# A scan step three slots later, and the first pair of an attention copied in three pieces behind six unused products, in a kernel of six layers

## The chip, the cores and the metric

The kernel runs on all eight cores of one Trainium2 chip, in one launch. Each core computes all tokens of one of two batch elements up to the last layer, and of that layer a quarter of the outputs; the cores do not wait for each other. Times are device microseconds (us) of the slowest core. A core has TensorE (PE, matrix products into PSUM; PEld are its weight loads), VectorE (DVE), ScalarE (ACT), GpSimd (POOL) and SyncE (SP); SP, ACT and POOL each have a queue from which they issue DMAs. An engine works through its instructions in order and waits for others on semaphores. PE's clock is granted at one of two levels, 2.4 GHz (1.00 in the rows) and 1.2 GHz (0.50).

## The reference

`x` is (2, 128, 64, 64). Two hybrid layers of a neighbourhood attention and a state-space scan over 4096 tokens, then attention, experts, a second attention and a long filter, each added to the residual. Cut to the two parts that the change touches:

```python
# layer 1: selective scan over the 4096 tokens, 256 channels x 16 states
dbl = einsum('bld,ed->ble', xc, x_proj_w)            # 8 rows for dt, 16 for B, 16 for C
delta = softplus(dt @ dt_proj_w + dt_proj_b)
h = exp(delta * A) * h + delta * B * xc              # for each state
y = sum over states of h * C + xc * D

# layer 3: causal attention, 8 heads of 16, on normalized tokens t
q, k, v = split(_ln_t(t) @ w_attn)
att = softmax(where(causal, q @ k.T / sqrt(16), -inf))
t = t + (att @ v) @ w_proj
```

## The kernel before

Channels lie on the 128 partitions, tokens (4096 columns) along the free dimension. The stages follow each other; each is made of blocks, and at the end of a block all engines meet, SP clears the block's semaphores (line 118), and the next block begins.

**The scan** (`selective_scan`, line 2280) goes through 8 passes of 512 tokens. A pass has 16 states, and a state has two halves of channels, so 32 slots. For each slot ACT makes a decay (line 2538) and DVE scans (line 2651); at most three decays are ahead of the scan. For each state POOL makes the drive (line 2606), PE spreads the row of C over the partitions (line 2443), DVE weighs h by it (line 2661; for the states 4, 6, 10 and 13 POOL does so, line 2589), and PE sums the weighed states (line 2472). Into these slots the order `AT` puts the steps that prepare the next pass, each in its own engine's queue: `rows` (PE projects the 40 rows, line 2427, slot 0), `copy_rows` (ACT casts them and copies them, lines 2508 and 2510, slot 8), `low_rows` (DVE subtracts the cast from the product, line 2632), `dt` (PE multiplies the 8 rows for the step size, line 2434, after both), then `mag` on ACT (lines 2516 and 2517, slots 14 and 15) and the softplus behind it. PE takes a slot's steps after the sum of that state; the product of the rows and that of the step size lie in the same PSUM bank, so `dt` waits for `low_rows`.

**The last attention** has two blocks. `split_qkv` (line 459) normalizes the tokens, and projects queries and keys, all of the queries first: 16 products of 512 columns (line 490), cast by ACT (line 507), the rest that the cast loses subtracted by DVE (line 514). The values follow (line 500), copied by DVE (line 522). POOL clears the first pair's tiles (`clear_feed`). `attention_pairs` (line 539) then takes the heads in four pairs. For the first pair SP copies the rows of each head from the projected tiles into the pair's tiles, first a quarter of the columns and then the other three (`feed_first`, line 629), 12 copies each. POOL stores the projected tiles to DRAM (line 595), from which SP loads the later pairs (lines 617 to 620). For each tile of 128 queries PE makes products with the keys (`maximum`, line 724), DVE reduces each to its maximum (line 830); the maxima are transposed, cast, and placed by SP as extra rows of the queries (line 637), so that the scores (line 696) come out with the maximum taken off. ACT exponentiates (line 814) and PE weighs the values (line 747). PE's order is written out: 22 tiles of maxima first, then two scores and up to five tiles in two steps.

Of the kernel before, what the change touches and what calls it, by code (L numbers as in the profile page):

```python
# [440 lines left out]
def attention_l3(nc, k, dram, X):  # L441
# [4 lines left out]
    with ExitStack() as c:  # L446
# [3 lines left out]
        q0_buf, k0_buf = m.sb("l3_q0", [P, T], F32R), [m.sb(f"l3_k0{u}", [P, T], F32R) for u in range(2)]  # L450

        parts = [[m.sb(f"l3_part{side}{n}", [P, T], F32R) for n in range(2)] for side in range(2)]
        with ExitStack() as c2:
            XN = Memory(nc, c2).sb("l3_xn", [P, TOK])
            split_qkv(nc, k, "l3p", X, XN, w, v_all, q0_buf, k0_buf, parts)
        attention_pairs(nc, k, "l3s", 1.0 / D3 ** 0.5, v_all, q0_buf, k0_buf, parts, qk_dram, ctx_dram, dram["c_heads"], X, w_out)


def split_qkv(nc, k, tag, X, XN, w, v_all, q0_buf, k0_buf, part):

    with ExitStack() as c:
# [7 lines left out]
        sides = [(b, side) for b in range(BATCH) for side in range(2)]  # L469

        def columns(g):
            return slice(g % NB * CH, (g % NB + 1) * CH)

        @block.gpsimd
        def _(pool):
# [3 lines left out]
            clear_feed(pool, q0_buf, k0_buf, cleared)  # L479

        @block.tensor
        def _(pe):
            pe.wait_ge(k["l3_loaded"], 32)
            for g in range(len(sides) * NB):
                b, side = sides[g // NB]
                if side == 0:
                    pe.wait_ge(normed, b * NB + g % NB + 1)
                if g >= R:
                    pe.wait_ge(low, g - R + 1)
                pe.matmul(ps[:, g % R, :], w[:, side * P:(side + 1) * P],  # L490
                          XN[:, b * T + g % NB * CH:b * T + (g % NB + 1) * CH], start=True, stop=True).then_inc(ready, 1)
            for g in range(BATCH * NB):

                if g < R:
                    pe.wait_ge(low, len(sides) * NB - R + g + 1)
# [5 lines left out]
                mm.then_inc(v_ready, 1)  # L501

        @block.scalar
        def _(act):
            for g in range(len(sides) * NB):
                act.wait_ge(ready, g + 1)
                act.activation(part[g // NB % 2][0][:, columns(g)], ps[:, g % R, :], ACT.Copy).then_inc(high, 1)

        @block.vector
        def _(dve):  # L510
            for g in range(len(sides) * NB):
                dve.wait_ge(high, g + 1)
                hi, lo = part[g // NB % 2]
# [12 lines left out]
def clear_feed(pool, q, kk, cleared):  # L526

    count = 0
    for tile, row in ((q, None), (kk[0], 32), (kk[1], HB + 32)):
        pool.memset(tile[:, :].bitcast(F32), 0.0).then_inc(cleared, 1)  # L530
        count += 1
        if row is not None:
            pool.wait_ge(cleared, count)
            pool.memset(tile[row:row + 32, :].bitcast(F32), 1.0).then_inc(cleared, 1)
# [2243 lines left out]
```

## Time and profile before

| | us |
|---|---|
| median of 3 runs | 2724.88 |
| lowest, highest | 2722.69, 2730.05 |
| the profiled execution | 2705.98 |
| its span, first to last instruction, core 5 | 2704.2 |
| spans of the other cores | 2681.7 to 2700.7 |
| PE, DVE, ACT, POOL busy on core 5 | 2330.2, 1985.0, 1499.2, 824.5 |

The profile is of one execution. A row of busy time gives a stretch, its length, the busy us of each engine with its instructions, PE's granted clock, the busy share of the DMA engines and what they moved in GB/s. A row of a timeline gives start, length, engine, line, operation and tiles, how many instructions are merged, and in brackets how long the engine was idle before and what ended that. Tile names are the program's, without buffer numbers (`l_q`, `l_k` and `l_part` are the tiles of the last attention's queries, keys and projected rows).

### The profile page before, as it was taken

What the parts mean: (1) busy time and instruction counts of PE and PEld (TensorE: products, weight loads), DVE (VectorE), ACT (ScalarE), POOL (GpSimd) and SP (SyncE); (2) the same over time, 40 slices, a digit from 0 to 9 for tenths busy, and PEclk for the clock granted to TensorE, in tenths of its full rate; (3) what the DMA queues carried; (4) which work ended last, traced back from release to release, by engine and by line L of the source; (5) the groups of instructions that cost most, each with busy time, mean ns of one, the idle gap of its engine ahead of it and who ended that gap; (6) DMA issues with size and microseconds to landing.
All of it is one profiled execution on the core that took longest, in us unless ns stands there. A gap on an engine that the chain in (4) does not pass through costs nothing. (4 is left out here: it accounts for less than half of the span.)

```text
span 2704.2 us, 38942 instructions; the slowest of 8 cores (2681.7 to 2704.2 us)
## 1 busy us (share of the span) xinstructions
PE 2330.2 (86%) x13169; PEld 1248.6 (46%) x13169; DVE 1985.0 (73%) x3774; ACT 1499.2 (55%) x2763; POOL 824.5 (30%) x610
## 2 busy tenths in 40 slices
PE   4989966778877779999889699999999999976898
PEld 3766742233333226777565333333333333323665
DVE  6767765899999977777567578788888877645443
ACT  4877853555555535667503045556666676633664
POOL 2223231988888860000346110000000000021542
PEclk9999986999999999999889579999999999987999
DMA  3000001222222200000000610000000000125551
GB/s 111 2 2 2 2 16 42 79 79 79 81 93 86 79 23 1 1 1 1 9 1 1 172 38 21 6 26 34 8 25 35 5 3 5 33 94 158 165 160 57
DMA packets 60312, 124.06 MB, mean 46 GB/s; under 512 B 10876, under 2 KB 38884, under 8 KB 54436
## 3 DMA queue, kind: packets, MB, share of 16 engines
q1 hardware_dynamic: 59396, 110.89, 13.7%
q0 software_dynamic: 720, 10.68, 1.0%
q8 instruction: 107, 1.75, 0.3%
q14 instruction: 89, 0.73, 0.1%
HBM read 94.87 MB, written 23.27 MB: 44 GB/s over the span
## 5 line engine op out<-in xcount | busy, mean ns | idle before, releaser
L830 DVE TENSOR_REDUCE l3s_part_max<-l3s_max_ps 128x1 f32<-128x512 f32 (+3 forms) x1152 | 674.4, 640 | 186.2 <-PE l3s_max_ps L724 123.3
L814 ACT ACTIVATE l3s_weights<-l3s_exp_ps 128x1024 f32<-128x1024 f32 (+1 forms) x576 | 517.8, 952 | 373.7 <-PE l3s_exp_ps L696 231.4
L2472 PE MATMUL ss_y_ps<-ss_hc,ident 128*128 128x512 f32 x512 | 264.8, 644 | 76.9 <-POOL ss_hc L2589 33.0
L2606 POOL TENSOR_TENSOR ss_drive<-ss_dx,ss_b_row 128x1024 f32<-128x1024 f32 x128 | 313.4, 2467 | 47.3 <-DVE ss_h L2651 45.6
L2651 DVE TENSOR_TENSOR_SCAN ss_h<-ss_decay,ss_state,ss_drive 128x512 f32<-128x512 f32 x256 | 312.6, 1266 | 0.0
L747 PE MATMUL l3s_out_ps<-l3s_weights,l_v_all 128*32 128x512 f32 (+3 forms) x2304 | 302.7, 588 | 0.0
L2538 ACT ACTIVATE ss_decay<-ss_delta,mb_a 128x512 f32<-128x512 f32 x256 | 174.9, 689 | 204.9 <-DVE ss_h L2651 204.8
L602 POOL TENSOR_TENSOR l_part<-l_q,l_k 128x512 f32<-128x512 f32 x8 | 10.2, 1271 | 838.5 <-DMA l_k<-l_ctx 838.5
L724 PE MATMUL l3s_max_ps<-l_k,l_q 48*128 48x512 f32 (+3 forms) x576 | 199.9, 503 | 42.6 <-DMA l_k<-l_part 21.5
L724 PE MATMUL l3s_max_ps<-l_part 48*128 48x512 f32 (+3 forms) x576 | 182.8, 461 | 16.4 <-DVE l3s_part_max L830 11.2
L2472 PEld LDWEIGHTS ss_y_ps<-ss_hc,ident 128*128 128x128 f32 x512 | 98.4, 201 | 193.7 <-issue 76.1
L724 PEld LDWEIGHTS l3s_max_ps<-l_k,l_q 48*128 48x128 f32 x576 | 88.5, 201 | 204.6 <-DVE l3s_part_max L830 158.9
L2096 ACT ACTIVATE na_prob<-na_neg,na_low 128x330 f32<-128x330 f32 x256 | 143.7, 562 | 62.7 <-DVE na_low L2152 62.7
L2152 DVE CUSTOM_DVE_ANT_0 na_neg<-na_s_ps,na_table 128x330 f32<-128x330 f32 x256 | 113.0, 499 | 68.0 <-PE na_s_ps L2024 67.8
L724 PEld LDWEIGHTS l3s_max_ps<-l_part 48*128 48x128 f32 x576 | 78.4, 185 | 181.6 <-DVE l3s_part_max L830 156.8
L1834 DVE TENSOR_TENSOR lf_w_low<-lf_w_ps,lf_w_high 128x512 bf16<-128x512 f32 x128 | 86.3, 690 | 96.1 <-ACT lf_w_high L1822 96.1
L1751 PE MATMUL lf_w_ps<-lf_toep,lf_u 128*128 128x512 f32 x384 | 130.7, 455 | 13.5 <-DMA lf_u<-stu_u_freq 10.4
L1072 DVE CUSTOM_DVE_ANT_0 l2s_prob<-l2s_score_ps,l2s_zero 128x512 f32<-128x512 f32 (+2 forms) x144 | 92.7, 647 | 55.7 <-PE l2s_score_ps L974 39.4
L1037 ACT ACTIVATE l2s_high<-l2s_turned_ps 128x512 fp32r<-128x512 f32 (+2 forms) x144 | 80.7, 560 | 89.5 <-PE l2s_out_ps L1001 84.2
L1736 POOL TENSOR_TENSOR lf_toep<-stu_toep_raw,lf_toep 128x544 fp32r<-128x544 f32 x64 | 86.8, 1358 | 136.3 <-ACT lf_toep L1807 136.0
L974 PE MATMUL l2s_score_ps<-l_k,l_q 128*128 128x512 f32 (+3 forms) x432 | 120.5, 406 | 3.3 <-POOL l2s_ones L1058 2.8
L2661 DVE TENSOR_TENSOR ss_hc<-ss_h,ss_c_ps 128x1024 f32<-128x1024 f32 x96 | 115.4, 1202 | 3.8 <-issue 1.7
(371 smaller groups left out, 4525.4 us busy)
## 6 DMA issues: line engine op xcount, KB each, us to landing
ss_b_row<-ss_rows_dram SPq DMA_DIRECT2D x32, 1024.0 KB, 4.8
stu_toep_raw<-stu_spectra SPq DMA_DIRECT2D x128, 136.0 KB, 3.2
ss_c_row<-ss_rows_dram SPq DMA_DIRECT2D x32, 256.0 KB, 4.9
l_qk<-l_part POOLq DMA_DIRECT2D x4, 2048.0 KB
stu_u_freq<-ot_u_hat SPq DMA_DIRECT2D x32, 256.0 KB, 4.2
lf_u<-stu_u_freq SPq DMA_DIRECT2D x32, 256.0 KB, 3.5
l_ctx<-l3s_out SPq DMA_DIRECT2D x128, 34.0 KB
l_part<-l_qk SPq DMA_DIRECT2D x32, 128.0 KB
```

Source lines behind the costliest of these rows:

```text
L724: mm = pe.matmul(max_ps[:, g % M_RING, 0:width], q[p % 2][r:r + QROWS, (SB * s + t) * P:(SB * s + t + 1) * P], kk[p % 2][u][r:r + QROWS, c ...
L747: mm = pe.matmul(out_ps[r:r + 32, q0:CH], v_all[:, at:at + 32], weights[:, e % PW_RING, u, q0:CH], start=(j < 2), stop=(j >= SB * s + SB - ...
L814: act.activation(weights[:, e % PW_RING, :, q0:CH], exp_ps[:, e % E_RING, :, q0:CH], ACT.Exp, scale=scale)\
L830: dve.tensor_reduce(part_max[:, u, t, ck:ck + 1], max_ps[:, g % M_RING, 0:width], AX, ALU.max).then_inc(reduced, 1)
L974: mm = pe.matmul(out, q[a][:, rows], kk[b][:, cols], start=(i == 0), stop=(i == 2), skip_group_check=True)
L1751: mm = pe.matmul(w_ps[:, g % W_BANKS, :], u[:, un, f, par, :], toep[tn][:, s % T_RING, :, late:late + OWN_R * NK], start=(un + tn == 0), s ...
L2096: act.activation(prob[:, g % PROB_RING, :], neg[:, h, :], ACT.Exp, scale=-1.0, bias=low[:, h:h + 1], accum_out=total[:, t % RING, h:h + 1] ...
L2472: mm = pe.matmul(y_ps[:, half, :], k["ident"][:, :], hc[:, g % HC_RING, half, :], start=(n == 0), stop=(n == NST - 1), skip_group_check=True)
L2538: act.activation(decay[:, s % A_RING, :], delta[:, g // NST % 2, half, :], ACT.Exp, scale=a[:, half, g % NST:g % NST + 1])\
L2606: pool.tensor_tensor(drive[:, g % U_RING, :, :], dx[:, c % 2, :, :], row, ALU.mult).then_inc(S["driven"], 1)
L2651: dve.tensor_tensor_scan(h[:, g % H_RING, half, :], decay[:, s % A_RING, :], drive[:, g % U_RING, half, :], state[:, g % NST, half:half + ...
L2661: dve.tensor_tensor(hc[:, g % HC_RING, :, :], h[:, g % H_RING, :, :], row, ALU.mult).then_inc(S["weighed"], 1)
```

## The change

In the scan the order alone changes. In the last attention, the projection takes queries and keys of a column chunk one after the other; the first pair's rows are copied in three pieces, a first and a second quarter of the columns inside the projection block (by SP, and half of the second piece by ACT), and the second half of the columns by POOL at the start of the next block, ahead of its stores. Both heads' keys share one tile, which is cleared by one memset of ones, by pieces. PE ends the projection block with six products whose result nobody reads. The loads of the second pair move from the first to the fourth block of scores.

```diff
 def split_qkv(nc, k, tag, X, XN, w, v_all, q0_buf, k0_buf, part, fed_first):
+        PIECES = (slice(0, T // FEEDS), slice(T // FEEDS, 2 * T // FEEDS), slice(2 * T // FEEDS, T))
+
+        def feed_rows(eng, u, piece):
+            at = PIECES[piece]
+            eng.wait_ge(cleared, CLEARS * (piece + 1))
+            eng.wait_ge(low, 2 * (at.stop // CH))
+            for n in range(3):
+                dst = slice(u * HB + n * D3, u * HB + (n + 1) * D3)
+                for tile, side, which in ((q0_buf, 0, n // 2), (k0_buf, 1, n % 2)):
+                    eng.dma_start(tile[dst, at].bitcast(F32), part[side][which][u * D3:(u + 1) * D3, at].bitcast(F32))\
+                       .then_inc(fed_first[piece], 16)
 
         def columns(g):
-            return slice(g % NB * CH, (g % NB + 1) * CH)
+            return slice(g // 2 * CH, (g // 2 + 1) * CH)
...
+            for piece in PIECES:
+                clear_feed(pool, q0_buf, k0_buf, piece, cleared)
+
+        @block.sync
+        def _(sp):
+            for u in range(2):
+                feed_rows(sp, u, 0)
+            feed_rows(sp, 0, 1)
...
                 mm.then_inc(v_ready, 1)
+            pe.wait_ge(v_copied, NB - R + 1)
+            for _ in range(WARM):
+                pe.matmul(ps[:, 0, :], k["ident"][:, :], XN[:, 0:CH], start=True, stop=True)
...
+            feed_rows(act, 1, 1)
...
+CLEARS = 2
+WARM = 6
+def clear_feed(pool, q, kk, at, cleared):
+    pool.memset(q[:, at].bitcast(F32), 0.0).then_inc(cleared, 1)
+    pool.memset(kk[:, at].bitcast(F32), 1.0).then_inc(cleared, 1)
...
 def attention_pairs(...):
             pool.memset(hidden[:, :], NEG).then_inc(hidden_made, 1)
+            for u in range(2):
+                for n in range(3):
+                    dst, at = slice(u * HB + n * D3, u * HB + (n + 1) * D3), slice(2 * T // FEEDS, T)
+                    for tile, side, part in ((q[0], 0, n // 2), (kk[0], 1, n % 2)):
+                        pool.dma_start(tile[dst, at].bitcast(F32), qk_parts[side][part][u * D3:(u + 1) * D3, at].bitcast(F32)).then_inc(half_loaded, 16)
+            pool.wait_ge(half_loaded, 192)
             for n in range(4):
...
-            for go in range(2):
-                feed_first(go)
             place(0)
...
-                if B == 0:
+                late = 3 if B < NSB else 0
+                if B == late:
                     sp.wait_ge(parts_stored, 64)
-                    sp.wait_ge(cleared, 5)
-                if B % NSB < FEEDS and B // NSB + 1 < NP3:
-                    feed(B // NSB + 1, B % NSB)
+                    sp.wait_ge(cleared, CLEARS)
+                if 0 <= B % NSB - late < FEEDS and B // NSB + 1 < NP3:
+                    feed(B // NSB + 1, B % NSB - late)
...
-            pe.wait_ge(hidden_made, 1)
             fed = set()
...
                         if p == 0:
-                            pe.wait_ge(loaded[0][min(quarter, 1)], 192)
+                            if quarter < 2:
+                                pe.wait_ge(loaded[0][quarter], 192)
+                            else:
+                                pe.wait_ge(half_loaded, 192)
...
-AT = {"rows": 0, "copy_rows": 8, "low_rows": 6, "dt": 6, "mag": (15, 14), "em": 16, "log": 19,
+AT = {"rows": 0, "copy_rows": 8, "low_rows": 9, "dt": 8, "mag": (15, 14), "em": 16, "log": 19,
```

## Rows read from the trace of the kernel before

**Rows 1.** Busy time by stretch, core 5: length, PE, PEld, DVE, ACT, POOL; clock, DMA.

```profile
1489.60:1498.80 9.20, 0.00 (x0) 0.00 (x0) 0.00 (x0) 0.00 (x0) 0.16 (x1) 0.57 0.70 107
1515.20:1525.20 10.00, 0.01 (x2) 0.01 (x2) 1.73 (x5) 0.00 (x0) 0.00 (x0) 0.50 0.82 97
1525.20:1540.50 15.30, 14.46 (x33) 6.99 (x33) 12.30 (x23) 0.00 (x0) 1.59 (x3) 0.50 0.94 345
1540.50:1585.00 44.50, 43.07 (x175) 17.27 (x176) 26.89 (x52) 16.63 (x20) 17.48 (x5) 0.50 0.15 49
```

**Rows 2.** Timeline of PE, 1466 to 1545 us: projections, then maxima.

```profile
1466.29 13.90 PE L490 MATMUL l3p_ps<-l_xn,l_w 128*128 128x512 f32 x32
1480.02 7.31 PE L500 MATMUL l3p_ps<-l_w,l_xn 128*128 128x128 f32 x64
1498.84 0.47 PE L724 MATMUL l3s_max_ps<-l_k,l_q 48*128 48x128 f32 x2 [11.51 <-DMA l_k<-l_part]
1525.19 1.22 PE L724 MATMUL l3s_max_ps<-l_k,l_q 48*128 48x512 f32 x3 [9.99 <-DMA l_k<-l_part]
```

**Rows 3.** Timeline of DVE and SP, 1466 to 1490 us, the end of the projections.

```profile
1468.81 3.29 DVE L514 TENSOR_TENSOR l_part<-l3p_ps,l_part 128x512 fp32r<-128x512 f32 x5
1481.46 6.79 DVE L522 COPY l_v_all<-l3p_ps 128x128 f32<-128x128 f32 x32
1489.56 0.67 SPq L629 DMA_DIRECT2D l_q<-l_part  x1
```

**Rows 4.** Timeline of DVE, 1498 to 1528 us: the reductions of the maxima.

```profile
1500.76 0.76 DVE L830 TENSOR_REDUCE l3s_part_max<-l3s_max_ps 128x1 f32<-128x256 f32 x2 [0.69 <-PE l3s_max_ps L730]
...
1526.02 2.48 DVE L830 TENSOR_REDUCE l3s_part_max<-l3s_max_ps 128x1 f32<-128x512 f32 x4 [8.99 <-PE l3s_max_ps L724]
```

**Rows 5.** Timeline of SP and POOL, 1497 to 1527 us: issues of copies and stores.

```profile
1497.03 0.57 SPq L629 DMA_DIRECT2D l_q<-l_part  x1
1508.75 3.64 SPq L629 DMA_DIRECT2D l_k<-l_part  x1
1525.45 1.59 POOL L595 DMA_DIRECT2D l_qk<-l_part  x3 [25.66 <-DMA l_k<-l_part]
```

**Rows 6.** Waits, scan stage: waiting line, releaser, us in total, times, longest.

```profile
DVE mb_dbl L2632 <- ACT ss_rows L2510: 21.9, 7, 3.4
```

**Rows 7.** Timeline of DVE, second scan pass, 560 to 584 us.

```profile
560.76 0.69 DVE L2632 TENSOR_TENSOR mb_dbl<-ss_work_ps,mb_dbl 40x512 fp32r<-40x512 f32 x1 [3.38 <-ACT ss_rows L2510]
...
577.76 1.28 DVE L2651 TENSOR_TENSOR_SCAN ss_h<-ss_decay,ss_state,ss_drive 128x512 f32<-128x512 f32 x1
...
582.38 2.45 DVE L2651 TENSOR_TENSOR_SCAN ss_h<-ss_decay,ss_state,ss_drive 128x512 f32<-128x512 f32 x2
```

**Rows 8.** Timeline of PE and POOL in the same pass, 559 to 570 us.

```profile
559.55 0.50 PE L2443 MATMUL ss_c_ps<-mb_dbl,mb_pick 104*128 104x512 f32 x1
568.15 1.98 PE L2434 MATMUL ss_work_ps<-ss_rows,mb_w_dt 8*128 8x512 f32 x4
567.45 2.34 POOL L2589 TENSOR_TENSOR ss_hc<-ss_h,ss_c_row 128x1024 f32<-128x1024 f32 x1 [1.13 <-DVE ss_h L2651]
```

**Rows 9.** Timeline of ACT in the same pass, 570 to 584 us.

```profile
570.39 0.67 ACT L2516 ACTIVATE ss_mag<-ss_work_ps,mb_cols 128x512 f32<-128x512 f32 x1
...
576.14 0.67 ACT L2538 ACTIVATE ss_decay<-ss_delta,mb_a 128x512 f32<-128x512 f32 x1
...
582.03 1.30 ACT L2538 ACTIVATE ss_decay<-ss_delta,mb_a 128x512 f32<-128x512 f32 x2
```

**Rows 10.** Busy time of 1556 to 1584 us, cores 0 and 5.

```profile
1556.00:1584.00 28.00, 24.82 (x161) 10.50 (x161) 23.15 (x44) 13.96 (x18) 4.65 (x2) 1.00 0.17 56
1556.00:1584.00 28.00, 26.93 (x111) 9.77 (x109) 16.78 (x32) 10.11 (x13) 5.70 (x2) 0.50 0.13 35
```

**Rows 11.** Span and mean granted clock of a core.

```profile
core 2: 2696.3 us, clock 0.939
```

**Rows 12.** Busy time behind the row projection of the second scan pass, core 5.

```profile
559.00:565.80 6.80, 4.99 (x12) 1.74 (x10) 5.01 (x5) 3.17 (x7) 1.83 (x1) 1.00 0.00 0
```

More of the change, by code:

```diff
@@ L483, in _ @@
             pe.wait_ge(k["l3_loaded"], 32)
-            for g in range(len(sides) * NB):
-                b, side = sides[g // NB]
+            for g in range(2 * NB):
+                side = g % 2
                 if side == 0:
-                    pe.wait_ge(normed, b * NB + g % NB + 1)
+                    pe.wait_ge(normed, g // 2 + 1)
                 if g >= R:
                     pe.wait_ge(low, g - R + 1)
-                pe.matmul(ps[:, g % R, :], w[:, side * P:(side + 1) * P],
-                          XN[:, b * T + g % NB * CH:b * T + (g % NB + 1) * CH], start=True, stop=True).then_inc(ready, 1)
+                pe.matmul(ps[:, g % R, :], w[:, side * P:(side + 1) * P], XN[:, columns(g)], start=True, stop=True).then_inc(ready, 1)
             for g in range(BATCH * NB):
                 if g < R:
-                    pe.wait_ge(low, len(sides) * NB - R + g + 1)
+                    pe.wait_ge(low, 2 * NB - R + g + 1)
                 else:
@@ L523, in _, with attention_pairs @@
                 ins.then_inc(v_copied, 1)
[L526 to L534, printed above, removed]
-            count += 1
-            pool.wait_ge(cleared, count)
-def attention_pairs(nc, k, tag, scale, v_all, q0_buf, k0_buf, qk_parts, qk_dram, ctx_dram, c_heads, X, w_out):
+CLEARS = 2
[3 more added lines that the diff above has]
+    pool.memset(kk[:, at].bitcast(F32), 1.0).then_inc(cleared, 1)
+def attention_pairs(nc, k, tag, scale, v_all, q0_buf, k0_buf, qk_parts, fed_first, qk_dram, ctx_dram, c_heads, X, w_out):
     with ExitStack() as c:
@@ L699, in score @@
                     d0 = (j - SB * s) * P
+                    if e < 2:
+                        pe.wait_ge(hidden_made, 1)
                     for u in range(2):
@@ L724, in maximum @@
                     mm = pe.matmul(max_ps[:, g % M_RING, 0:width], q[p % 2][r:r + QROWS, (SB * s + t) * P:(SB * s + t + 1) * P],
-                                   kk[p % 2][u][r:r + QROWS, ck * CH:ck * CH + width], start=True, stop=True)
+                                   kk[p % 2][r:r + QROWS, ck * CH:ck * CH + width], start=True, stop=True)
                     if ck < s:
```

41 lines of the change are left out of this document (17 added, 24 removed).

## The prediction

> **What bounds the kernel now.** The change touches two stages, so I read each by itself and not the page's means. First the busy time by stretch at the start of the last attention [rows 1], then the timeline there for TensorE (PE), VectorE (DVE) and the queues [rows 2 to 5]. For the scan I read who waited for whom, and one pass (the second of eight) engine by engine [rows 6 to 9]. Times are of core 5, the slowest.
>
> The projections of the last attention end on PE at 1487.33 (the end of the 7.31 us of value products) and on DVE at 1488.25 [rows 2, 3]. The next block's first instruction comes at 1489.56, 1.31 us later [rows 3]. From there the chain is the copies that SyncE (SP) issues: the first product of maxima waits for them until 1498.84 [rows 2]. DVE, which reduces each product, then paces PE, and both stop again: PE for 9.99 us, DVE for 8.99 us, until the second group of copies has landed at about 1525 [rows 2, 4]. PE was idle from 1487.4, and its clock fell to half (1.2 GHz) behind that gap: 0.57 on the mean to 1498.8, 0.50 in the three stretches from 1515.2 to 1585 [rows 1]. Up to 1540.5 this costs little, as DVE's reductions set the pace (12.30 us busy of 15.3, and the rest short waits). From 1540.5 the scores begin and PE is busy 43.07 of 44.5 us at 0.50: there PE at half clock is the bound [rows 1].
>
> In the scan I take DVE as the bound: its largest wait by far is one in each of seven passes, 21.9 us in all, in front of the low part of the projected rows, which waits for ScalarE (ACT) [rows 6]. In the pass read here it is idle 3.38 us, to 560.76 [rows 7].
>
> **Part 1, the last attention.** (a) Copies in the projection block. A copy of a quarter's columns is issued every 0.62 us: the first at 1489.56, the thirteenth at 1497.03 [rows 3, 5], and the product that waited for twelve ran at 1498.84. With queries and keys interleaved, two column chunks of both are split once four DVE subtractions are done. Five took 3.29 us from 1468.81 [rows 3], so SP can start near 1471.5. The clears are shorter and no longer in the way: a quarter of the 3.5 us memsets for each tile, from 1465.7 on. SP's 18 issues take 18 x 0.62 = 11.2 us, to 1483; ACT issues six more behind its last cast, where it has no other work until the scores. The added waits (SP's and ACT's for clears and subtractions) have nothing else queued behind them. The bytes are 24 copies of 64 KB, 1.6 MB; at the 107 GB/s of the stretch from 1489.6 [rows 1] that is 15 us, to about 1487. So both pieces have landed when the block ends, and what sets the start is the block's own end.
>
> (b) The six products. PE did 32 projection products in 13.90 us, 0.434 us each; each unused product is two of these, so 12 x 0.434 = 5.2 us [rows 2]. They run behind the value products, 1487.33 to 1492.5, with DVE's copies (to 1488.25) beside them. Their one added wait is for the fifth of eight value copies on DVE, past by then. They therefore set the end of the block, and the 1.31 us of block change follows: the first maximum at 1493.85 instead of 1498.84. Gain 5.0 us; without the products it would be up to 4.2 us more, the cover being the clock only.
>
> (c) The stop in the middle. The third block of maxima needs the second piece, which is long there. Gain 9.0 us, the idle time of DVE, not the 9.99 of PE, since DVE paces this stretch [rows 4].
>
> (d) The clock. It stays full over the block change, which matters in the first maxima: DVE waited 0.69 us for PE at a narrow tile, one of three such rows [rows 4], 2.0 us in all. The price is between nothing and these 2.0 us. No row shows maxima alone at full clock. I take 0.7: about a third of that run-in falls into the time for which the clock stayed full behind the last product before (1487.33 to about 1490.9, from the mean of 0.57 in the stretch that follows [rows 1]). I expect the clock to fall again in the maxima: they give PE the lightest work of this stage, each pair of products waiting for some 1.3 us of DVE. The score phase is then entered at half clock as before, and nothing is gained there.
>
> (e) The last piece, on GpSimd's (POOL) queue. Twelve issues of 128 KB ahead of the four stores of 2 MB. An issue there took 1.59/3 = 0.53 us, the slowest copy issue on SP was 3.64 us [rows 5]. At the first, transfer sets the end: 1.6 MB at 97 GB/s (the copies alone, 1515.2 to 1525.2 [rows 1]) is 16 us, to 1510; at the second, 12 x 3.64 = 44 us, to 1538. I take 1510, the row of the same queue. The first maxima that need this piece are the 41st tile, 17 tiles behind the first scores; these come at about 1526 now, and a tile takes DVE two reductions of 0.62 us [rows 4], so not before 1547: it costs nothing by either. Queued behind POOL's new wait for it are the stores, 8.4 MB at 345 GB/s [rows 1], 24 us, and the clears, 7 us: ready at about 1542 (1569 at the worst). The next pair's rows, which wait for both, are asked for behind the fourth block, in the written order after the 71st tile, past 1526 + 47 x 1.24 = 1584. SP, free of 24 copies, places the maxima earlier than before. Nothing is late next but the block end itself.
>
> Sum of part 1: 5.0 + 9.0 + 0.7 = 14.7 us.
>
> **Part 2, the scan.** The low rows go from slot 6 to 9 on DVE, the step-size product from slot 6 to 8 on PE. The DVE stall does not vanish: next in DVE's queue is the third weighing, which needs the spread row that PE makes behind the row projection, 559.55 + 0.50 = 560.05 [rows 8]. It ran behind the low rows, 560.76 + 0.7 = 561.5 [rows 7], so it comes 1.4 us earlier; the low rows then cost 0.7 us three slots on. DVE is 0.7 us ahead. On PE the step-size product now stands behind the sum of the fifth state, whose weighing is POOL's: 567.45 for 2.34 us [rows 8], now 1.4 us earlier, so done at 568.4. Four sum products (1.75 us) lie between: the step-size product starts at 570.15 instead of 568.15, and its first half (1.1 us) is there at 571.3. ACT took it at 570.39 [rows 9], so ACT is 0.9 us late from there. Its slack is just that: the scan at 577.76 uses a decay finished at 576.81, the second scan of the pair from 582.38 (start 583.55) one finished at 582.68 [rows 7, 9]. So DVE's lead of 0.7 us is gone by 577.76, and it ends 0.1 us behind. Seven passes: 0.5 us lost. Bounds: a gain of 5 us (7 x 0.7) if ACT is not late, a loss as in rival 3.
>
> **Sum.** 14.7 - 0.5 = 14 us. The profiled execution took 2705.98 us (span 2704.2, 1.8 around it): 2692 by this. The runs shown have a median 19 us above the profiled one; the stretches that I read are not a part of that difference as far as the rows tell, so I take the same 14 us from the median: 2724.9 - 14 = 2711.
>
> **The rivals.**
> 1. The clock stays full through maxima and scores. Core 0, at 1.00, did 161 products in 28 us where core 5 at 0.50 did 111 [rows 10]. The 175 products of 1540.5 to 1585 would take 175/161 x 28 = 30.4 us, 14 us less, with 1 us more in the maxima: 2696. Against it: a PE busy 97% of the time did not leave half clock on core 5 for 44 us [rows 1]. In the Trainium skill, "TensorE: Matmul & The Clock Gate", Part 1 (the HAM clock gate), half rate is the idle state and sustained activity releases the clock; by that rule the six products would keep it and this rival would hold. The trace agrees that idling lowers it, and disagrees that being busy is enough to raise it (0.50 over 44.5 us). Chance 0.10.
> 2. Only luck of the clock: the slow pair of cores regain it with the others. Six cores had 1.00 from 1556 to 1584, core 5 had 0.50 [rows 10]. Then core 2 would be the slowest, at 2696.3 [rows 11], 7.9 us under core 5: 2703. Nothing in the change aims at it, but it may fall so. Chance 0.15.
> 3. The scan turns dear, and the kernel ends slower. If PE, waiting 1.4 us longer for POOL's weighing, falls to half clock there, four sums and half of the step-size product take twice their 2.6 us, ACT is 3.5 us late and not 0.9, and DVE loses 2.75 us in each of seven passes, 19 us against 14.7 gained: 2730. It decides from 2.1 us a pass. Against it: behind the row projection PE was busy 4.99 of 6.80 us, with waits of about 1 us, and kept 1.00 [rows 12]. Chance 0.07.
> 4. The copies land late. If SP's issues in the projection block go at the pace that the larger ones had (about 2 us), the first piece is there at 1497 and the start gains only 1 to 2 us, the stop in the middle still goes: 9 to 10 us, less 0.5: 2716. For it: six of ACT's copies share the transfer with SP's. Chance 0.12.
> 5. The change does not do what it says: some other wait (the maxima's placing, under the load of the stores) takes the stop's place. 5 us are left: 2720. Chance 0.06.
>
> **How the numbers follow.** The forecast, 2711, has 0.50, its own terms putting it between 2705 and 2715. Range: I leave out part of rival 1 below, and rivals 3 and some of 5 above: 2698 to 2720. A difference of 0.3% (8.2 us) is about what a measurement of this kernel tells from none, so faster means under 2716.7: the forecast, rivals 1 and 2, and half of 4, 0.80; the same 0.17; slower 0.03.
>
> **What would show each step.** The block change some 5 us later and the first maximum some 5 us earlier than before, no waits of microseconds for copies between maxima, the clock at 1.00 over the block change and 0.50 in the stretch before the scores (1.00 there would be rival 1). The third weighing of each scan pass in the place of the low rows as the one that waits, 2.7 us, and ACT's step-size work waiting for PE. A scan stage shorter or longer by over 5 us would make part 2 wrong; a first maximum after 1497 would make part 1 wrong.

## The result, and the profile after

The changed kernel took 2696.26 us (median; 2693.26 to 2730.29) beside 2727.47 us (2722.69 to 2739.59) for the kernel before, a ratio of 0.9872 with an interval of 0.983 to 0.9913. The forecast was 2711 us in a range of 2698 to 2720: the sign held, and the gain was larger than the range allowed. The ratio leaves out executions in which one die ran over 1% longer than the other at a lower clock. A second comparison, taken apart from the first (the thirteenth experiment), gave 0.9916 (0.9887 to 0.9946), 23 us.

The stages say where the time went. Each number is the mean over the eight cores of one profiled execution of each kernel (2705.98 and 2693.26 us):

| stage | before | after | forecast |
|---|---|---|---|
| scan, first to last step | 498.5 | 487.1 | 499.0 |
| projections of the last attention, products included | 21.0 | 28.2 | 26.2 |
| last product to first maximum | 11.6 | 1.3 | 1.3 |
| first maximum to first score | 42.0 | 32.0 | 32.3 |
| first score to the 84th tile of maxima | 91.0 | 94.2 | 91.0 |
| end of the maxima to end of kernel | 330.7 | 338.6 | 330.7 |

From the first projection to the first score it is 13.1 us less (74.6 to 61.5; forecast 14.7). The scan is 11.4 us shorter where I had it 0.5 us longer. The last two rows give time back, both by TensorE's clock: 0.50 for longer on more cores in the first of them, 0.81 on one die in the second. The cores' mean span fell by 16.2 us in all (2693.5 to 2677.3); each stretch left out of the table differs by less than 3 us.

The timeline of the changed kernel at the start of the last attention, core 7, its slowest (start, length, engine, line, operation, names, shapes, count, idle before); it answers [rows 2 to 5]:

```profile
1447.88 15.55 PE L508 MATMUL l3p_ps<-l_xn,l_w 128*128 128x512 f32 x32
1463.26 8.33 PE L517 MATMUL l3p_ps<-l_w,l_xn 128*128 128x128 f32 x64
1471.42 5.32 PE L521 MATMUL l3p_ps<-l_xn,ident 128*128 128x512 f32 x12
1478.09 0.33 PE L743 MATMUL l3s_max_ps<-l_k,l_q 48*128 48x128 f32 x2 [1.35 <-PEq L118]
...
1452.98 0.67 SPq L479 DMA_DIRECT2D l_q<-l_part  x1
...
1464.39 0.57 SPq L479 DMA_DIRECT2D l_k<-l_part  x1
...
1466.65 0.60 ACTq L479 DMA_DIRECT2D l_k<-l_part  x1
...
1479.79 0.76 DVE L849 TENSOR_REDUCE l3s_part_max<-l3s_max_ps 128x1 f32<-128x256 f32 x2 [0.69 <-PE l3s_max_ps L749]
...
1496.03 2.48 DVE L849 TENSOR_REDUCE l3s_part_max<-l3s_max_ps 128x1 f32<-128x512 f32 x4
...
1478.59 0.75 POOL L615 DMA_DIRECT2D l_q<-l_part  x1 [0.34 <-issue]
...
1495.37 0.57 POOL L620 DMA_DIRECT2D l_qk<-l_part  x1 [10.78 <-DMA l_k<-l_part]
```

SP issues from 5.1 us behind the first projection to 1464.96, ACT until 1467.25. The first maximum waits for nothing but the block change, and no row of microseconds for a copy stands between the maxima any more. GpSimd's third piece had landed 16.8 us behind its first issue. But the projection products took 15.55 us where they took 13.90 [rows 2]: the granted clock was 0.81 there for 15 us.

Busy time by stretch of the same core (length, PE, PEld, DVE, ACT, POOL; granted clock, DMA): first maximum on, the stretch in which the stop stood, and the scores; it answers [rows 1]:

```profile
1478.10:1495.90 17.80, 16.38 (x44) 8.11 (x44) 13.17 (x30) 0.00 (x0) 6.68 (x14) 0.52 0.77 90
1495.90:1510.50 14.60, 13.65 (x31) 6.50 (x30) 12.38 (x25) 0.00 (x0) 1.62 (x4) 0.50 0.99 363
1510.50:1554.10 43.60, 42.17 (x173) 16.77 (x172) 26.87 (x52) 16.64 (x20) 6.96 (x2) 0.50 0.23 78
677.60:684.10 6.50, 5.32 (x14) 2.46 (x14) 5.91 (x6) 3.29 (x8) 2.36 (x1) 1.00 0.08 14
```

The clock is at 0.50 (1.2 GHz) through the maxima and the first scores, with TensorE busy 42.17 of 43.6 us. The last row lies behind the row projection of a scan pass and answers [rows 12]: it stayed at 1.00.

In the scan, the second pass of the changed kernel, engine by engine; it answers [rows 7 to 9]:

```profile
552.46 1.22 DVE L2680 TENSOR_TENSOR ss_hc<-ss_h,ss_c_ps 128x1024 f32<-128x1024 f32 x1 [1.38 <-issue]
...
558.38 0.68 DVE L2651 TENSOR_TENSOR mb_dbl<-ss_work_ps,mb_dbl 40x512 fp32r<-40x512 f32 x1
...
567.76 1.28 DVE L2670 TENSOR_TENSOR_SCAN ss_h<-ss_decay,ss_state,ss_drive 128x512 f32<-128x512 f32 x1 [0.37 <-POOL ss_hc L2608]
...
570.40 1.28 DVE L2670 TENSOR_TENSOR_SCAN ss_h<-ss_decay,ss_state,ss_drive 128x512 f32<-128x512 f32 x1 [0.25 <-ACT ss_decay L2557]
571.60 1.86 DVE L2657 SCALAR_TENSOR_TENSOR ss_err<-ss_err,ss_em 128x1024 f32<-128x1024 f32 x1
...
580.36 1.19 DVE L2662 TENSOR_TENSOR ss_delta<-ss_relu,ss_ln 128x1024 f32<-128x1024 f32 x1
...
563.92 0.69 ACT L2535 ACTIVATE ss_mag<-ss_work_ps,mb_cols 128x512 f32<-128x512 f32 x1 [1.63 <-PE ss_work_ps L2453]
...
577.95 2.38 POOL L2625 TENSOR_TENSOR ss_drive<-ss_dx,ss_b_row 128x1024 f32<-128x1024 f32 x1
580.51 3.25 POOL L2608 TENSOR_TENSOR ss_hc<-ss_h,ss_c_row 128x1024 f32<-128x1024 f32 x1 [0.19 <-DVE ss_h L2670]
```

The wait now stands ahead of the third weighing, ACT waits for the step products, and the scans of slots 16 and 17 wait 0.37 and 0.25 us behind that: as forecast in kind. (The profile puts the 0.37 down to GpSimd's weighing that ended at 567.7; by the kernel's semaphores that scan needs only the fifth state's weighing, done at 560.8, and its decay, done at 567.6.) Who waited for whom on VectorE in the scan, all passes, answers [rows 6]:

```profile
DVE ss_hc L2680 <- issue: 14.1, 7, 3.3
DVE ss_h L2670 <- POOL ss_hc L2608: 2.5, 7, 0.4
DVE ss_h L2670 <- ACT ss_decay L2557: 1.7, 7, 0.2
```

The wait ahead of the third weighing is 2.0 us a pass, where I had 2.7. The row of [rows 6], 21.9 us on core 5, is 18.8 on core 7; it became 14.1 and 4.2 us there, so VectorE's waits hardly fell in sum. Over the scan of core 7 VectorE was busy for 475.3 us and idle for 22.4 before, busy for 466.3 and idle for 21.7 after. What no step of mine had is in the durations. Of one tile's instructions (count: shortest/median/longest in ns, first and last start), first before, then after:

```profile
L2643 DVE TENSOR_TENSOR ss_delta<-ss_relu,ss_ln x7: 3284/3291/3295, 519.6 to 905.3; 128x1024 f32<-128x1024 f32 x7
L2638 DVE SCALAR_TENSOR_TENSOR ss_err<-ss_err,ss_em x7: 1199/1207/1221, 511.5 to 897.1; 128x1024 f32<-128x1024 f32 x7
```

```profile
L2662 DVE TENSOR_TENSOR ss_delta<-ss_relu,ss_ln x7: 1191/1191/1193, 518.4 to 893.8; 128x1024 f32<-128x1024 f32 x7
L2657 DVE SCALAR_TENSOR_TENSOR ss_err<-ss_err,ss_em x7: 1856/1871/1874, 509.6 to 885.0; 128x1024 f32<-128x1024 f32 x7
```

The sum of delta (the last addition of the softplus) fell by 2.10 us in every pass, the error's subtraction (what rounding cost the argument of its logarithm) rose by 0.66. Where the sum took 3.29 us, GpSimd had begun a drive product 0.15 us before; in the changed kernel it begins in a gap of GpSimd, between 580.33 and 580.51 above.

### The profile page after: what moved, and what is told of

Read it like the earlier page. It is cut to its first block and busy times, and to the rows that moved or that the text cites. A ratio compares the mean times of both kernels' runs of the same rounds, so it can differ in the third digit from the quotient of the medians.

```text
span 2691.3 us, 38992 instructions; the slowest of 8 cores (2665.6 to 2691.3 us)
## 1 busy us (share of the span) xinstructions
PE 2344.6 (87%) x13181; PEld 1259.4 (47%) x13181; DVE 1975.4 (73%) x3774; ACT 1500.5 (56%) x2763; POOL 808.5 (30%) x620
## 3 DMA queue, kind: packets, MB, share of 16 engines
q1 hardware_dynamic: 59204, 108.93, 13.1%
## 5 line engine op out<-in xcount | busy, mean ns | idle before, releaser
L1770 PE MATMUL lf_w_ps<-lf_toep,lf_u 128*128 128x512 f32 x384 | 140.8, 486 | 16.8 <-DMA lf_u<-stu_u_freq 13.2
L2680 DVE TENSOR_TENSOR ss_hc<-ss_h,ss_c_ps 128x1024 f32<-128x1024 f32 x96 | 115.0, 1198 | 17.1 <-issue 14.1
```

Of the source, the lines that this page charges most:

```text
L1770: mm = pe.matmul(w_ps[:, g % W_BANKS, :], u[:, un, f, par, :], toep[tn][:, s % T_RING, :, late:late + OWN_R * NK], start=(un + tn == 0), s ...
L2680: dve.tensor_tensor(hc[:, g % HC_RING, :, :], h[:, g % H_RING, :, :], row, ALU.mult).then_inc(S["weighed"], 1)
```

## The experiments

All times in the scan are of core 7. A pass is cut at the end of its slot 9 (GpSimd's weighing of the fifth state waits for that scan): what lies ahead holds the row projection, what lies behind holds the rest. Two parts, in the fifth of eight passes, from the starts and ends of the scans in each trace (6 to 11 have only one to four executions each and no ratio, so they are read by these stages alone):

| kernel | ahead | behind | pass | scan, mean of cores |
|---|---|---|---|---|
| before | 22.97 | 41.83 | 64.81 | 498.5 |
| after | 20.28 | 41.71 | 61.99 | 487.1 |
| 1, scan alone | 20.28 | 41.72 | 62.00 | 488.2 |
| 2, attention alone | 23.03 | 41.85 | 64.88 | 500.2 |
| 3, delta at slot 20 | 20.47 | 46.69 | 67.16 | 511.7 |
| 6, low rows alone | 20.28 | 41.72 | 62.00 | 487.9 |
| 7, step products alone | 22.87 | 42.03 | 64.90 | 500.6 |
| 8, before, delta at slot 22 | 22.98 | 41.86 | 64.83 | 501.3 |
| 9, less on GpSimd | 20.34 | 42.01 | 62.35 | 488.0 |
| 10, low rows twice | 18.99 | 42.48 | 61.46 | 482.4 |
| 11, more on GpSimd | 23.62 | 41.70 | 65.32 | 501.9 |

**1 and 2. The two parts by themselves.**

```diff
 1, on the kernel before:   -"low_rows": 6, "dt": 6   +"low_rows": 9, "dt": 8
 2, on the changed kernel:  -"low_rows": 9, "dt": 8   +"low_rows": 6, "dt": 6
```

> The kernel before with the two new places in the scan alone (low rows at slot 9, step products at slot 8); the last attention is untouched. My theory, formed on the two traces: the scan itself gained what I missed, because the sum of delta on VectorE no longer meets a product of GpSimd on its way (3.29 us in before, 1.19 us in after, in 7 of 8 passes). So here too: sum of delta 1.19 us, passes of 62.0 to 62.4 us in the middle of the scan, scan from first to last step 487 us (before 498.5), the last attention's stages as in before, and a time some 11 us under before (ratio 0.996). What I predicted: passes of 64.9 us, scan 498 us, ratio 1.000. Rival, the scan gained from something that only comes with the rest of the change (another layout in memory, another place of the half clock in the row projection): passes of 64 us or more, ratio 0.999 or higher.

> The changed kernel with the scan's two places put back (low rows and step products at slot 6): the last attention's part alone. My theory: the scan is that of before (498.5 us, sum of delta 3.29 us), the stretch from the first projection of the last attention to its first score is that of after (61.5 us, before 74.6), and the time lies 13 to 16 us under before (ratio 0.994 to 0.995), as my prediction had it for this part (14.7 us). Rival, the two parts are not independent (the attention's start gains only where the scan ends earlier, or its clock depends on what came before): the ratio of the two parts does not multiply to that of the whole change, 0.987. If the whole gain above the scan's 11 us sits here, ratio 0.991.

Measured: 0.9961 (0.9924 to 0.9998) and 0.9938 (0.991 to 0.9967). The scan alone has the passes of 62 us and the delta of 1.19 us; the attention alone has the scan of before. Each part shows its own stages without the other; together they are 1.0% (27 us). The attention alone ran at the full clock in its projections:

```profile
1464.08 13.90 PE L508 MATMUL l3p_ps<-l_xn,l_w 128*128 128x512 f32 x32
1477.81 7.31 PE L517 MATMUL l3p_ps<-l_w,l_xn 128*128 128x128 f32 x64
1484.96 5.32 PE L521 MATMUL l3p_ps<-l_xn,ident 128*128 128x512 f32 x12
```

26.2 us in all, 1.3 to the first maximum, 31.5 to the first score: 59.0 against 74.6 before, 15.6 us less, where I had 14.7. VectorE's first three waits for TensorE in the maxima, 0.69, 0.66 and 0.64 us before, were 0.44, 0.36 and 0.37 here. The two extra us of the changed kernel's profile are the clock of 0.81.

**3. The sum of delta back beside a product of GpSimd.**

```diff
-"make_delta": 21
+"make_delta": 20
```

> The changed kernel with one number altered: the sum of delta on VectorE at slot 20 in place of 21, so that it follows the first scan of a step and begins some 2.3 us earlier, 0.1 us after GpSimd has begun a drive product of 2.37 us. Nothing is computed otherwise, and nothing that it reads comes later. Theory, VectorE waits until GpSimd's running product is done and a sum takes 1.1 us from there: the sum of delta lasts 3.3 us again, a pass 64.0 to 64.4 us, the scan some 501 us (14 us more than in after, 2.1 us in each of 7 passes), ratio to before 0.991 to 0.993. Rival, the sum's length in before came from something else (its operand arriving late, a slow memory), and the scan gained from the earlier chain and PE's clock alone: the sum lasts 1.2 us, passes 62.0 to 62.4 us, ratio 0.987 as after.

```profile
L2662 DVE TENSOR_TENSOR ss_delta<-ss_relu,ss_ln x7: 3278/3289/3294, 522.1 to 917.9; 128x1024 f32<-128x1024 f32 x7
L2641 DVE SCALAR_TENSOR_TENSOR ss_xc<-ss_tanh_x,ss_half_x x7: 2366/2394/3377, 480.7 to 861.0; 128x1024 f32<-128x1024 f32 x7
```

3.29 us as expected, and the scan 24 us longer, not 14: behind slot 9 the middle passes have 44.2 to 46.7 us, as in some of them VectorE also waits 1.2 to 2.2 us ahead of the x product, and that is longer too. Ratio 0.9996 (0.9972 to 1.002). So such an overlap can undo the whole gain; that it made the gain did not follow yet.

**7 and 8. The short sum without the lead.**

```diff
 7, on the kernel before:  -"dt": 6            +"dt": 8
 8, on the kernel before:  -"make_delta": 21   +"make_delta": 22
```

> The kernel before with the step products alone moved to slot 8, the low rows left at slot 6. VectorE waits for the row projection at slot 6 as in before, so its third weighing comes no sooner. First theory: nothing is gained, since the gain needs VectorE not to stand at slot 6: passes of 64.7 us or more, the sum of delta 3.29 us, scan 498 us or more. Second theory, the later place of the products on TensorE is what gained: passes of 62 to 63 us.

> The kernel before with one number altered: the sum of delta on VectorE at slot 22 in place of 21, one scan of 1.27 us later, with low rows and step products where they were. If VectorE waits until GpSimd's running product is done and the sum then takes 1.1 us, it begins at 583.8 us in the trace of before (585.87 less 3.29 and 1.27 the other way round) where the product ends at 584.8: a sum of 2.0 to 2.1 us in place of 3.29, so passes of 63.4 to 63.8 us in place of 64.8, scan 489 to 491 us in place of 498.5. If the sum's length has another cause (its operands, its place behind the error's addition on GpSimd), it stays at 3.29 us or falls to 1.2, and the pass is 64.8 us or 62.7.

Tile rows of 7, then of 8:

```profile
L2643 DVE TENSOR_TENSOR ss_delta<-ss_relu,ss_ln x7: 1192/1193/1194, 519.1 to 908.3; 128x1024 f32<-128x1024 f32 x7
L2638 DVE SCALAR_TENSOR_TENSOR ss_err<-ss_err,ss_em x7: 1846/1855/1875, 510.3 to 899.5; 128x1024 f32<-128x1024 f32 x7
```

```profile
L2643 DVE TENSOR_TENSOR ss_delta<-ss_relu,ss_ln x7: 2170/2181/2194, 520.0 to 905.7; 128x1024 f32<-128x1024 f32 x7
L2622 DVE SCALAR_TENSOR_TENSOR ss_xc<-ss_tanh_x,ss_half_x x6: 3308/3318/3324, 524.5 to 845.3; 128x1024 f32<-128x1024 f32 x6
```

Neither guess about delta held to the end. In 7 it is 1.19 us, and the pass is still 64.9 us: scans waited 1.36 us for ACT at slots 15 to 17 and the error took 0.65 us more. Over the scan VectorE was busy for 8.4 us less than before and idle for 12.1 us more. In 8 it is 2.18 us as worked out (it starts at 582.98 and ends at 585.17, 1.09 us behind GpSimd's product), and the pass is 64.8 us: the x product next to it rose from 2.14 to 3.32. What one operation saved here, another paid. My theory that the short sum by itself makes the scan shorter fell.

**6. The low rows alone.**

```diff
-"low_rows": 6
+"low_rows": 9
```

> The kernel before with the low rows alone moved to slot 9, the step products left at slot 6 of TensorE's list. TensorE then stands at the step products until the low rows are there and goes on with them at once, some 2 us sooner after the low rows than in after, where the sums of a weighing of GpSimd lie between. First theory: the third weighing comes 2.4 to 2.9 us sooner as in after, nothing that VectorE needs next stands behind TensorE's wait for longer than its slack, the sum of delta clears GpSimd's product (1.2 us), passes of 61.5 to 62.5 us, scan 485 to 489 us, ratio 0.996. Second theory: TensorE's wait holds the sums and the spread rows that VectorE's next weighings need; passes of 63.5 us or more, scan 495 us or more, ratio 0.999 or above.

Scan 487.9 us, passes as in the changed kernel: the low rows' move is the whole gain, and the later place of the step products adds nothing (without it the waits for ACT are gone, and the error's subtraction takes 2.67 us). On core 7 the scan is 488.0 us in both, but divided otherwise: VectorE is busy for 470.6 us and idle for 17.4 here, 466.3 and 21.7 in the changed kernel. So the gain is not the length of one operation.

**9, 10 and 11. Who sets the pace behind slot 9.** GpSimd works there almost without a gap in both kernels (41.41 of 41.83 us, 41.09 of 41.71), so I tried it as the bound.

```diff
 9:   -relu[:, :, :], relu[:, :, :], err[:, :, :]      +relu[:, :, 0:32], relu[:, :, 0:32], err[:, :, 0:32]   (GpSimd)
 10:  +dve.tensor_tensor(dbl[LOW:...], ...).then_inc(S["twice"], 1)
 10:  +dve.wait_ge(S["twice"], c + 1)                  ahead of the same subtraction
 11:  +pool.tensor_tensor(dx[...], ...).then_inc(S["twice"], 1)
 11:  +pool.wait_ge(S["twice"], c + 1)                 ahead of the same product
```

> The changed kernel with GpSimd's subtraction of the rounding error cut to 32 of 512 columns (part of the computation is left out: the correction of delta in the other columns). It takes some 2.2 us of each pass out of GpSimd's row of work behind slot 9; VectorE's work is unchanged. New theory, after the sum of delta was found to be worth nothing (1.19 us in the kernel with the step products alone, with passes of 64.9 us): from the end of slot 9 on GpSimd runs without a gap and sets the end of the pass, 41.7 us later in every kernel so far, and VectorE stands here or there for it. So the stretch from slot 9's end to the next pass falls from 41.7 to 39.5 to 40.7 us (VectorE has 0.6 us of waits and some 1.6 us of longer operations there to give), the scan by 7 to 15 us. Rival, VectorE's own work sets the pace there: 41.7 us as before, scan 487 to 488 us.

> The changed kernel with the low rows computed twice on VectorE at slot 9 (the second writes the same values again after a wait for the first): 0.68 us and a wait more on VectorE in each pass, behind slot 9. New theory, GpSimd sets the pace there: slot 9's end to the next pass stays 41.7 to 42.0 us, scan 487 to 489 us, as what I predicted the low rows to cost there (0.7 us a pass) was not paid. Rival, VectorE's own work sets the pace: 42.4 to 42.6 us, scan 492 to 494 us.

> The changed kernel with GpSimd's product of delta and x computed twice (the second writes the same values again after a wait for the first): 2.35 us more on GpSimd in each pass, near its end, nothing more on VectorE. New theory: slot 9's end to the next pass grows from 41.7 to 43.5 to 44.2 us, scan to 500 to 505 us. Rival, VectorE sets the pace and GpSimd runs ahead by its ring of four drives: 41.7 to 42.3 us, scan 487 to 491 us.

Busy time ahead of slot 9's end and behind it, fifth pass: before, after, 9 and 10 (columns as above):

```profile
732.92:755.89 22.97, 17.56 (x35) 6.43 (x34) 19.71 (x20) 8.98 (x18) 15.05 (x7) 0.85 0.25 72
755.89:797.72 41.83, 34.70 (x78) 14.41 (x78) 41.55 (x33) 27.11 (x48) 41.41 (x17) 0.96 0.26 88
```

```profile
725.75:746.03 20.28, 15.83 (x34) 5.66 (x33) 18.91 (x18) 8.99 (x18) 15.37 (x7) 0.92 0.27 81
746.03:787.74 41.71, 34.36 (x80) 14.02 (x79) 40.94 (x36) 27.14 (x48) 41.09 (x17) 1.00 0.26 88
```

```profile
748.72:790.74 42.02, 35.19 (x78) 14.36 (x78) 41.06 (x35) 27.14 (x48) 39.39 (x17) 0.96 0.27 88
```

```profile
731.57:750.56 18.99, 14.56 (x35) 5.71 (x34) 18.91 (x18) 8.93 (x18) 15.09 (x7) 1.00 0.25 87
750.56:793.03 42.47, 35.24 (x78) 14.27 (x78) 42.06 (x35) 27.19 (x48) 41.43 (x17) 0.96 0.25 87
```

Behind slot 9 the reading of GpSimd as the bound fell. With 1.7 us less on it (41.09 to 39.39) the stretch is no shorter; with the low rows twice it is 0.76 us longer, VectorE being busy 42.06 of 42.47 us. In 11 the stretch stayed at 41.70. But the pass did not: the second product is paid for at the start of the next pass, where VectorE waits 3.2 us ahead of a weighing. The pass is 3.3 us longer than in the changed kernel, and the scan, 501.9 us, is the one that the theory with GpSimd as the bound had (500 to 505). So VectorE sets the pace behind slot 9, as I had taken it, but over a whole pass GpSimd has no room for 2.35 us more. And one more thing: 10 has the shortest scan of all, 482.4 us, since the part ahead took 18.99 us at a clock of 1.00. The row projection (PE rows; two passes of the changed kernel, then a pass of 10):

```profile
674.69 2.95 PE L2446 MATMUL ss_work_ps<-ss_xc,mb_w_x 128*40 128x512 f32 x4
...
799.73 1.91 PE L2446 MATMUL ss_work_ps<-ss_xc,mb_w_x 128*40 128x512 f32 x4
```

```profile
742.06 1.91 PE L2446 MATMUL ss_work_ps<-ss_xc,mb_w_x 128*40 128x512 f32 x4
```

In the pass with 2.95 us the end of slot 9 comes 21.66 us behind the pass's start, in that with 1.91 at 20.33 us.

**4 and 5. The clock of the last attention, and the products.**

```diff
 4:  +if u == 0 and n < 48: pe.matmul(max_ps[:, g % M_RING, 0:extra], ident, X[:, 0:extra])   ahead of a tile's product
 5:  -WARM = 6
 5:  +WARM = 0
```

> The changed kernel with 48 unused products of all 128 rows among the first 48 tiles of the maxima (one before the products of the first head of each tile, up to 320 columns in the first 24 tiles, 128 columns in the next 24); the maxima overwrite what they leave, so the output is the same. First theory (the rival of my prediction by which the clock stays at its upper level if TensorE is kept at work): granted clock 1.00 from the first maximum on, no 44 us at 0.50, tile 84 reduced some 12 to 16 us earlier than in after, time 10 to 15 us under after, ratio to before 0.982. Second theory (the clock falls in the maxima whatever work stands ahead of them or among them): the same 44 us at 0.50 or longer, the added products cost at that level 24 x 0.5 us and 24 x 0.2 us, so tile 48 comes some 15 us later than in after, ratio to before 0.992.

> The changed kernel without the six unused products at the end of its projections; everything else as in after. First theory, as I predicted: the products cost 5.2 us (26.2 against 21.0 us for the projections at full clock) and only cover the first piece's copies. If the copies land by the end of the block anyway, the projections take 21.0 us, the first maximum follows 1.3 us later, the clock falls 5 us sooner and comes back 5 us sooner: 5 us under after, ratio to before 0.985 to 0.986. Second theory, the copies are not yet there: the wait ahead of the first maximum grows from 1.3 us by up to 5.2 us and the time is that of after, 0.987. Third theory, the products are what keeps the first 24 tiles short (17.0 us with them): those take longer without, and the time lies above after.

Busy time of 4 from the first maximum to the first score:

```profile
1476.00:1520.20 44.20, 43.11 (x121) 18.85 (x120) 26.21 (x54) 0.00 (x0) 9.36 (x17) 0.57 0.84 228
```

TensorE was busy 43.11 of 44.20 us, also with products of all 128 rows, and the granted clock was 0.57 on the mean; the first score came 12.7 us later than without (44.2 against 31.5), ratio 0.9983 (0.9939 to 1.0028). This is against the rival by which work keeps the clock; the second theory had some 15 us and a ratio of 0.992. Without the products (5), the projections took 21.0 us and the block change grew to 2.29 us, with no wait for a copy behind it, so the copies were there without the products:

```profile
1470.12 0.33 PE L743 MATMUL l3s_max_ps<-l_k,l_q 48*128 48x128 f32 x2 [2.29 <-PEq L118]
```

First projection to first score 55.7 us against 59.0: the products cost 3.3 us (5.2 less 1.0 at the block change and 0.9 from the first maximum to the first score), where the prediction had up to 4.2, and the clock falls with or without them. Ratio 0.9891 (0.984 to 0.9941).

**12. Another share for GpSimd.**

```diff
-BY_POOL = (4, 6, 10, 13)
+BY_POOL = (2, 6, 10, 13)
```

> The changed kernel with one number altered: GpSimd weighs the steps 2, 6, 10 and 13 of a pass in place of 4, 6, 10 and 13, so VectorE weighs step 4 and no longer step 2. By the new theory this moves 2.35 us or more of GpSimd's work from behind slot 9, where it has no gap, to where it stands idle (2.6 and 1.1 us ahead of slot 9), and takes VectorE's wait of 1.4 us for the third spread row away: passes of 58.5 to 60.6 us in place of 62.0 to 62.4, scan 465 to 478 us, time 10 to 20 us under after, ratio to before 0.980 to 0.984. Rival, GpSimd then waits for its row of weights or VectorE for the next spread row, and the wait only changes its place: passes of 62 us or more, ratio 0.987 or above.

Ratio 0.9925 (0.9894 to 0.9957), scan 490.3 us, where the theory had 465 to 478. The first part of the fifth pass fell to 18.7 us and the second rose to 42.8; one pass of eight took 65.7 us. Since VectorE and not GpSimd is the bound behind slot 9, a weighing moved onto it there was paid again.

**13 and 14. The size again, and the best of it.** 13 is the changed kernel; 14 is 10 with `WARM = 0`.

> The changed kernel once more, against the kernel before on the same chip. First theory, the gain is what the stages show (scan 11 us, the last attention to its 84th tile 8 to 12 us): 20 to 26 us, ratio 0.990 to 0.993; projections at 26.2 us where the granted clock is 1.00 there (28.2 us at 0.81). Second theory, the first comparison was right as it stands: 31 us or more, ratio 0.987 or below.

> The changed kernel with the low rows computed twice (as in the run before of that name, 0.7 us more on VectorE in each pass behind slot 9) and without the six unused products. Theory, the clock in the row projection is worth more than 0.7 us of VectorE: passes of 61.4 to 61.6 us from the third on with the row projection in 1.91 us, scan 482 to 483 us (487 in the changed kernel), projections 21.0 us, first maximum 2.3 us later: some 8 us under the changed kernel, ratio to it 0.997. Rival, the scan of 482 us was chance: 487 to 492 us, with the half clock in the row projection of one or more of the middle passes, and the time that of the changed kernel without the products.

13: 0.9916 (0.9887 to 0.9946), as the stages have it. 14: 0.9896 (0.9873 to 0.992), the smallest ratio of that chip, though its interval overlaps that of 13. Six cores had scans of 482.4 us, cores 0 and 1 had 497 us. Busy time of core 0, then core 7, in the first third of the scan:

```profile
480.00:640.00 160.00, 135.43 (x247) 52.43 (x245) 146.51 (x125) 85.21 (x157) 136.49 (x57) 0.77 0.25 83
...
480.00:640.00 160.00, 125.98 (x269) 49.67 (x268) 156.62 (x134) 93.85 (x170) 145.90 (x61) 0.93 0.27 87
```

Cores 0 and 1 stood at a granted clock of 0.81 for 136 of these 160 us, the other six not at all, and the longer scans are theirs. Whether 14 beats the changed kernel is open by this measurement.

## Why the prediction missed

**Part 1 held, (a) to (c) and (e) within a microsecond.** The copies landed in the projection block, the products cost 5.2 us, the block change 1.3, the stop in the middle went, and the last piece cost nothing. The sum was 14.7 us; it is 15.6 where the clock was 1.00 and 13.1 in the changed kernel's own profile, with 0.81 in its projections. The 0.7 us of (d) for the first maxima were 0.8 in experiment 2.

**(d), the clock.** It fell to 0.50 again in the maxima as forecast, and rival 1 did not come. But "nothing is gained there" left out that something can be lost. The clock came back 14 to 17 us behind the first score on some cores and 43 us or more behind it on others, in both kernels, and an early core takes 88 to 91 us from the first score to the 84th tile where a late one mostly takes 97 to 99. Before, two of eight cores were late. In the changed kernel's profile two were, and two more fell back to 0.50 for 24 us (98 to 104 us for the four). In 3, 5, 9 and 11 to 14 all eight took 97 us or more. This goes with the change to the attention: in its ten profiles (without 4, which adds products there) 69 of 80 cores took 95 us or more, in the five profiles with the attention of before 8 of 40. It does not go with the six products, as 5 and 14 have none. I had put 0.15 on the slow pair joining the others; the reverse happened, and it gives back some 8 of the 15 us where it falls on all cores (99.2 against a mean of 91.0). The time of the slowest core shows less of this, as the two slowest cores before, 5 and 7, were the late ones (97.8 and 97.6). What decides it stays open.

**The step that failed is part 2.** "The low rows then cost 0.7 us three slots on", "ACT is 0.9 us late", "DVE's lead of 0.7 us is gone", 0.5 us lost. The lead of 1.4 us was there: at half clock slot 9's end moved from 22.93 to 21.66 us behind the start of the pass, 1.3 us. What I charged behind it was there too: 0.68 us for the low rows, 0.6 us of waits in slots 16 and 17. What I lacked was the other side: I took the durations of VectorE's operations as fixed. The stretch behind slot 9 is as long as it was, 41.7 against 41.8 us, since the sum of delta, 2.10 us shorter, pays for these and for the 0.66 us of the error. So what I charged against the lead was not lost, and the scan gained 11.4 us. I had read that pass only to 584 us [rows 7], and the sum lies at 587.13: the row of 3.29 us for a product that elsewhere takes 1.2 was never looked at. The bound of "a gain of 5 us" was therefore too small: it let a lead of 0.7 us stand and not 1.3.

Next to that, the clock: the pass that I read had the row projection at half clock, and I took it for all seven. With passes of another length the half-clock intervals fell elsewhere: on core 7 the row projection took 2.8 to 3.0 us in four of the five middle passes before, and in one after (1.9 to 2.4 in the others), and where it is faster slot 9 comes up to 1.4 us sooner still. On core 7 the parts ahead gave 11.8 us over seven passes, some 9 by the lead and 2.7 by the clock in two passes; the last pass gave 1.7 back, and the parts behind 0.4: 9.7 us. Four experiments show that the lead decides: the low rows alone (6) have it all, 7 and 8 shorten delta without the lead and gain nothing, and 10 pays in full for 0.7 us more behind. Why the stretch behind slot 9 comes out at 41.7 us both in 6 and in the changed kernel, with differently divided work, is not shown.

**The level.** I took 14 us off a median that lay 19 us above the profiled execution. The two parts by themselves give 27 us and the second comparison 23; the first has 35 (1.28% of 2727). On die 0, which after the projections had 0.81 only for 5 to 8 us, the median span fell by 26 us (2692.8 to 2666.4). With 11.4 us gained in the scan in place of 0.5 lost, my own sum is 26 us and the forecast 2699, just inside the range. The other 9 us of the first comparison stand in no stage of the two profiles. The intervals of the two comparisons of the whole change meet from 0.9887 to 0.9913; what part of their difference is the chip's was not separated.

## What to carry to other kernels

When a wait moves down an in-order queue, follow the pass to its end: list every operation of both engines behind the new place with its duration, and ask of each that is longer than its like what it was standing beside. A stage of many alike passes is to be read in several of them, since a granted clock need not fall on the same instructions in each. An operation that becomes shorter is worth nothing until the next one on its queue starts sooner.

## What was not expected of the hardware

A VectorE operation whose two tensors both lie in SBUF (delta, the error, the x product; 128x1024) took as long as if it waited for GpSimd's running product: the sum of delta ended 1.09 us behind that product both in 8 and, on core 7, before (775.64 to 778.93, the product to 777.84). The sum of delta took 3.29, 2.18 or 1.19 us and the error 2.67, 2.31, 1.87 or 1.21 us for the same work, by when they began. This waiting lies inside the duration of the operation and counts as busy time. GpSimd's products in turn took 3.25 to 3.36 us where one of these ran at their start, 2.36 us otherwise. In the Trainium skill, "SBUF — State Buffer", section "SBUF: two separate sides", VectorE and GpSimd share a port pair as an exclusive lock, and the loser waits for the whole instruction; these rows agree. The weighing with its row in PSUM kept to 1.18 to 1.22 us in all passes, and the scans to 1.25 to 1.28 us, beside the same products. By the words of that section the scans, with two inputs in SBUF, would wait as well; here they did not, and the measurement decides.

Beside the two levels named at the start, which are all that the kernel before shows, the changed kernel's profile has a granted clock of 0.81. It lasted 7 to 15 us in the projections of the last attention on all eight cores. From the last maximum on it came back seven times, for 15.2 us each, on die 1 (342 to 348 us to the end) and once, for 5 to 8 us, on die 0 (331 to 334). Span and clock of the dies of the changed kernel:

```profile
die 0 (median of its cores): 2666.4 us, clock 0.946
die 1 (median of its cores): 2688.9 us, clock 0.933
```

The Trainium skill, "TensorE: Matmul & The Clock Gate", Part 1, has a limiter that takes a whole die to 13/16 of the clock under dense products. The 0.81 agrees, and so does its spread over die 1 here. In 13 and 14 it does not: cores 0 and 1 had 0.81 (42 us and more), and cores 2 and 3 of the same die never.
